# Other step tables and another order of the first loads in a fused attention and expert-adapter kernel

### Which function is being tuned?

```python
x = hidden_states                                  # (2, 1024, 512), float32
xn = (x - mean(x)) / sqrt(var(x) + 1e-5)           # layer norm over the last axis

# attention: 32 query heads, 8 key/value groups, head size 128, causal
q, k, v = xn @ Wq + bq, xn @ Wk + bk, xn @ Wv + bv
q, k = rope(q), rope(k)
probs = softmax(where(causal, q @ k.T / sqrt(128), lowest))
attn = (probs @ v).reshape(B, S, 4096) @ Wo + bo

# adapters: 8 experts of rank 16, gated by a softmax less a threshold
base = xn @ W_base.T + b_base
adapted = softmax(xn @ W_gate.T) - sigmoid(xn @ W_thr.T + b_thr) / 8
weights = adapted * (adapted >= 0)
weights = weights / (sum(weights) or 1)
moe = einsum('nd,erd->ner', xn, A) * weights @ B * 2

out = x + attn + base + moe
```

### What does the change do?

Nearly all step tables get other numbers. No operation is added or removed, and each keeps its shape; one normalization of a tile of x (the second) goes from ScalarE to VectorE. In the first stage the mask's transpose moves from ahead of the second query tile's transpose and the first projection to behind both, its load goes ahead of the identity's and of the first weights', and the second query weights are loaded and copied sooner. In the last group the gate's products, its steps and the last products get other places. The diff, without some tables for weights and low parts:

```diff
-SCORE_AT = (0, 0, 2, 2, 4, 8, 11, 16)
-PROJ_AT = (1, 5, 9, 19)
-V_AT = (3, 14)
-TURN_AT = (9, 10, 14, 21, 23, 24, 24, 26, 28, 31)
-ATTEND_AT = (16, 20, 22, 24, 25, 26, 29, 31, 31, 32)
-OUT_AT = (36, 37, 43, 44)
-MAX_AT = (0, 0, 3, 3, 5, 12, 14, 19)
-NORM_AT = (4, 5, 5, 5, 13, 15, 17, 20)
-CROSS_AT = (2, 7, 14, 22)
-P_LOW_AT = (14, 15, 18, 22, 23, 24, 24, 27, 29, 31)
-EXP_AT = (1, 4, 5, 6, 11, 15, 15, 18)
-P_HIGH_AT = (14, 15, 15, 20, 23, 25, 26, 27, 30, 34)
-LOAD_WQ_AT = (1, 13)
-LOAD_WK_AT = (15,)
-LOAD_WV_AT = (15,)
-LOAD_RESIDUAL_AT = 19
-LOAD_WO_AT = (26, 28, 29, 38)
+SCORE_AT = (0, 0, 3, 3, 5, 8, 10, 15)
+PROJ_AT = (1, 6, 9, 17)
+V_AT = (4, 14)
+TURN_AT = (9, 9, 14, 21, 22, 24, 24, 26, 28, 30)
+ATTEND_AT = (18, 19, 21, 24, 26, 27, 30, 30, 31, 32)
+OUT_AT = (33, 36, 40, 44)
+MAX_AT = (0, 1, 3, 3, 6, 9, 13, 18)
+NORM_AT = (4, 5, 5, 5, 12, 16, 18, 20)
+CROSS_AT = (3, 8, 13, 22)
+P_LOW_AT = (15, 15, 18, 22, 23, 24, 26, 28, 29, 30)
+EXP_AT = (0, 2, 3, 4, 10, 17, 17, 19)
+P_HIGH_AT = (11, 12, 17, 22, 23, 23, 25, 27, 32, 34)
+LOAD_WQ_AT = (0, 7)
+LOAD_WK_AT = (13,)
+LOAD_WV_AT = (18,)
+LOAD_RESIDUAL_AT = 7
+LOAD_WO_AT = (18, 24, 26, 36)
...
-X_TURN_AT = (15, 24, 37, 38, 52, 59, 61, 70, 73, 77)
-FIRST_PROJ_AT = (30, 59, 65, 92)
-FIRST_V_AT = (68, 91)
-STATS_AT = (0, 0, 1, 4, 17, 30, 44, 56)
-X_LOW_AT = (0, 3, 55, 59, 60, 60, 79, 82, 87, 87)
-FIRST_CROSS_AT = (42, 64, 80, 90)
-X_NORM_AT = (10, 10, 13, 21, 46, 53, 53, 53)
-X_NORM_BY = (ACT_NORM, ACT_NORM, ACT_NORM, ACT_NORM, ACT_NORM, ACT_NORM, ACT_NORM, ACT_NORM)
-X_HIGH_AT = (0, 1, 21, 37, 42, 46, 49, 76, 79, 81)
-FIRST_HIGH_AT = (5, 37, 14, 47, 89, 92)
-FIRST_ROT_HIGH_AT = (48, 73, 83, 96)
-FIRST_V_HIGH_AT = (78, 90)
-VARIANCE_AT = (0, 15, 40, 62)
-FIRST_ROOT_AT = (0, 11, 27, 52)
-ROOT_AT = (0, 30, 55, 71)
-FIRST_LOW_AT = (0, 13, 0, 17, 71, 90)
-FIRST_ROTATE_AT = (6, 19, 51, 89)
-MASK_TURN_AT = 23
-FIRST_ROT_LOW_AT = (40, 40, 62, 90)
+X_TURN_AT = (12, 23, 33, 39, 45, 55, 57, 79, 81, 85)
+FIRST_PROJ_AT = (24, 52, 68, 94)
+FIRST_V_AT = (76, 85)
+STATS_AT = (0, 0, 5, 7, 20, 24, 50, 51)
+X_LOW_AT = (0, 0, 45, 45, 47, 49, 77, 77, 81, 87)
+FIRST_CROSS_AT = (32, 75, 75, 90)
+X_NORM_AT = (3, 5, 12, 33, 38, 53, 57, 59)
+X_NORM_BY = (ACT_NORM, DVE_NORM, ACT_NORM, ACT_NORM, ACT_NORM, ACT_NORM, ACT_NORM, ACT_NORM)
+X_HIGH_AT = (0, 0, 28, 33, 33, 42, 52, 61, 72, 75)
+FIRST_HIGH_AT = (0, 37, 9, 51, 84, 92)
+FIRST_ROT_HIGH_AT = (58, 75, 88, 96)
+FIRST_V_HIGH_AT = (72, 93)
+VARIANCE_AT = (0, 7, 29, 63)
+FIRST_ROOT_AT = (0, 8, 24, 57)
+ROOT_AT = (0, 26, 45, 73)
+FIRST_LOW_AT = (0, 4, 3, 22, 75, 86)
+FIRST_ROTATE_AT = (13, 52, 63, 77)
+MASK_TURN_AT = 31
+FIRST_ROT_LOW_AT = (40, 64, 64, 81)
...
-GATE_AT = (3, 6)
-BASE_AT = (10, 17)
-GTURN_AT = 19
-GATE_COPY_AT = (7, 7)
-GATE_MAX_AT = 6
-GATING_AT = 13
-GATED_AT = 19
-LAST_WQ_AT = (16, 21)
-RESIDUAL_AT = 20
-LAST_OUT_AT = (33, 39)
+GATE_AT = (5, 5)
+BASE_AT = (10, 14)
+GTURN_AT = 18
+GATE_COPY_AT = (6, 9)
+GATE_MAX_AT = 7
+GATING_AT = 11
+GATED_AT = 20
+LAST_WQ_AT = (11, 19)
+RESIDUAL_AT = 23
+LAST_OUT_AT = (34, 47)
...
-FIRST_LOADS = (("xq", 0), ("xq", 1), ("x", 0), ("ident", 0), ("wq0", 0), ("mask", 0), ("wq0", 1),
-               ("x", 1), ("bias", 0), ("x", 2), ("qtable", 0), ("wq", 1), ("wk", 0), ("x", 3),
-               ("wv", 0), ("table", 1), ("bthr", 0), ("table", 0), ("wk", 1), ("wv", 1),
-               ("wq", 2))
+FIRST_LOADS = (("xq", 0), ("xq", 1), ("x", 0), ("mask", 0), ("ident", 0), ("wq0", 0), ("wq0", 1),
+               ("x", 1), ("x", 2), ("bias", 0), ("wq", 1), ("qtable", 0), ("x", 3), ("wk", 0),
+               ("wv", 0), ("table", 1), ("bthr", 0), ("table", 0), ("wk", 1), ("wq", 2),
+               ("wv", 1))
```

More of the change, by code:

```diff
@@ L60 @@
 LAST_WO = 2 * GROUPS + 2
-SCORE_AT = (0, 0, 2, 2, 4, 8, 11, 16)
-PROJ_AT = (1, 5, 9, 19)
-V_AT = (3, 14)
-TURN_AT = (9, 10, 14, 21, 23, 24, 24, 26, 28, 31)
-ATTEND_AT = (16, 20, 22, 24, 25, 26, 29, 31, 31, 32)
-OUT_AT = (36, 37, 43, 44)
-MAX_AT = (0, 0, 3, 3, 5, 12, 14, 19)
-NORM_AT = (4, 5, 5, 5, 13, 15, 17, 20)
-CROSS_AT = (2, 7, 14, 22)
-V_LOW_AT = (5, 19)
-P_LOW_AT = (14, 15, 18, 22, 23, 24, 24, 27, 29, 31)
-CTX_LOW_AT = (23, 37)
-EXP_AT = (1, 4, 5, 6, 11, 15, 15, 18)
-V_HIGH_AT = (6, 17)
-P_HIGH_AT = (14, 15, 15, 20, 23, 25, 26, 27, 30, 34)
@@ L105 @@
-STATS_AT = (0, 0, 1, 4, 17, 30, 44, 56)
-X_LOW_AT = (0, 3, 55, 59, 60, 60, 79, 82, 87, 87)
-FIRST_CROSS_AT = (42, 64, 80, 90)
-FIRST_V_LOW_AT = (83, 93)
-X_NORM_AT = (10, 10, 13, 21, 46, 53, 53, 53)
-X_NORM_BY = (ACT_NORM, ACT_NORM, ACT_NORM, ACT_NORM, ACT_NORM, ACT_NORM, ACT_NORM, ACT_NORM)
-X_HIGH_AT = (0, 1, 21, 37, 42, 46, 49, 76, 79, 81)
-FIRST_HIGH_AT = (5, 37, 14, 47, 89, 92)
-FIRST_ROT_HIGH_AT = (48, 73, 83, 96)
-FIRST_V_HIGH_AT = (78, 90)
-VARIANCE_AT = (0, 15, 40, 62)
-FIRST_ROOT_AT = (0, 11, 27, 52)
@@ L117 @@
-ROOT_AT = (0, 30, 55, 71)
-FIRST_LOW_AT = (0, 13, 0, 17, 71, 90)
-FIRST_ROTATE_AT = (6, 19, 51, 89)
-MASK_TURN_AT = 23
+SCORE_AT = (0, 0, 3, 3, 5, 8, 10, 15)
[7 more added lines that the diff above has]
+CROSS_AT = (3, 8, 13, 22)
+V_LOW_AT = (6, 19)
+P_LOW_AT = (15, 15, 18, 22, 23, 24, 26, 28, 29, 30)
@@ new lines @@
+CTX_LOW_AT = (23, 35)
+EXP_AT = (0, 2, 3, 4, 10, 17, 17, 19)
+V_HIGH_AT = (5, 17)
+P_HIGH_AT = (11, 12, 17, 22, 23, 23, 25, 27, 32, 34)
+CTX_HIGH_AT = (22, 34)
+ROT_HIGH_AT = (9, 10, 18, 25)
+WO_HIGH_AT = (25, 28, 36, 42)
+WQ_HIGH_AT = (9, 12)
+WK_HIGH_AT = (21,)
+WV_HIGH_AT = (17,)
+ROTATE_AT = (1, 4, 10, 19)
+ROT_LOW_AT = (8, 9, 15, 23)
+WO_LOW_AT = (27, 33, 37, 41)
+WQ_LOW_AT = (1, 11)
+WK_LOW_AT = (19,)
+WV_LOW_AT = (19,)
+LOAD_WQ_AT = (0, 7)
+LOAD_WK_AT = (13,)
+LOAD_WV_AT = (18,)
+LOAD_RESIDUAL_AT = 7
@@ new lines @@
+LOAD_WO_AT = (18, 24, 26, 36)
[5 more added lines that the diff above has]
+FIRST_CROSS_AT = (32, 75, 75, 90)
+FIRST_V_LOW_AT = (88, 92)
+X_NORM_AT = (3, 5, 12, 33, 38, 53, 57, 59)
+X_NORM_BY = (ACT_NORM, DVE_NORM, ACT_NORM, ACT_NORM, ACT_NORM, ACT_NORM, ACT_NORM, ACT_NORM)
+X_HIGH_AT = (0, 0, 28, 33, 33, 42, 52, 61, 72, 75)
+FIRST_HIGH_AT = (0, 37, 9, 51, 84, 92)
```

### Where does the old version spend its time?

How to read it: one execution, slowest core, us unless ns; L and a number is a source line. 1 busy time by engine, 2 the same in 40 slices (tenths; PEclk the granted TensorE clock), 3 DMA queues, 4 the chain that set the end, 5 groups by cost and what they waited for, 6 DMA issues and landing times.

```text
span 353.0 us, 5948 instructions; the slowest of 8 cores (351.5 to 353.0 us)
## 1 busy us (share of the span) xinstructions
PE 336.0 (95%) x2113; PEld 303.3 (86%) x2113; DVE 267.8 (76%) x589; ACT 189.7 (54%) x378; POOL 199.7 (57%) x136
## 2 busy tenths in 40 slices
PE   0699998999999999999999999999999999999996
PEld 0689988898989898898989998998989998898884
DVE  3879689987896878686876878686977878667552
ACT  2586445636644645645544646645544746565550
POOL 0358677545773387817682477817681467833650
PEclk9999999999999999999999999999999999999999
DMA  7946102050440040051340040051230042007501
GB/s 170 325 110 216 63 0 89 2 175 7 148 121 0 2 145 6 0 181 32 116 121 0 3 149 3 0 180 52 98 119 2 2 149 91 29 2 205 95 0 59
DMA packets 12972, 28.84 MB, mean 82 GB/s; under 512 B 1552, under 2 KB 1808, under 8 KB 12944
## 3 DMA queue, kind: packets, MB, share of 16 engines
q1 hardware_dynamic: 12944, 28.47, 26.3%
HBM read 27.94 MB, written 0.52 MB: 81 GB/s over the span
## 4 chain that ended last, share of the span: by engine, by line
PE 90%; DVE 5%; DMA 2%; issue 1%; SPq 1%; POOL 0%; ACT 0%; DVEq 0%
PE ring L1036 13%; PE ring L1040 12%; PE ring L1032 12%; PE ring L1149 9%; PE attended L1040 5%; PE attended L1036 5%; PE summed_out L1032 5%; PE attended L1032 5%; PE summed_out L1040 5%; PE summed_out L1036 5%; PE scores L1032 5%; PE scores L1040 5%; PE scores L1036 5%; DMA crossed<-in_masks 2%; DVE crossed L835 2%; DVE rot L832 1%
## 5 line engine op out<-in xcount | busy, mean ns | idle before, releaser
L623 ACT ACTIVATE probT<-ring 128x512 fp32r<-128x512 f32 (+1 forms) x80 | 42.8, 546 | 68.4 <-PE ring L1149 67.8
L875 DVE TENSOR_TENSOR probT<-ring,probT 128x512 fp32r<-128x512 f32 (+1 forms) x80 | 49.9, 632 | 24.9 <-ACT probT L623 24.7
L570 POOL TENSOR_TENSOR rot<-rot,crossed 128x512 f32<-128x512 f32 x31 | 42.2, 1362 | 34.1 <-DVE crossed L835 34.1
L712 ACT ACTIVATE prob<-prob,row_max 128x128 f32<-128x128 f32 (+3 forms) x64 | 49.2, 769 | 18.5 <-DVE row_max L861 18.4
L541 POOL TENSOR_TENSOR wq_parts<-wq_raw,wq_parts 128x1024 fp32r<-128x1024 f32 x15 | 37.3, 2486 | 31.9 <-ACT wq_parts L623 31.9
L861 DVE CUSTOM_DVE_ANT_0 prob<-scores,mask 128x128 f32<-128x128 f32 (+3 forms) x64 | 47.1, 754 | 5.2 <-PE scores L1040 4.5
L541 POOL TENSOR_TENSOR wo_parts<-wo_raw,wo_parts 128x512 fp32r<-128x512 f32 x28 | 36.5, 1306 | 25.3 <-ACT wo_parts L623 25.3
L869 DVE TENSOR_SCALAR prob<-prob,row_inv 128x128 f32<-128x128 f32 (+3 forms) x64 | 43.6, 681 | 2.3
L1149 PE MATMUL ring<-ident,prob 128*128 128x128 f32 x288 | 42.1, 273 | 0.0
L1149 PEld LDWEIGHTS ring<-ident,prob 128*128 128x128 f32 x288 | 33.9, 140 | 3.6
L1032 PE MATMUL scores<-kT,qT 128*128 128x512 f32 (+3 forms) x96 | 34.8, 362 | 0.5 <-DVE row_max L861 0.5
(11 more groups left out here) (149 smaller groups left out, 789.8 us busy)
## 6 DMA issues: line engine op xcount, KB each, us to landing
wq_raw<-in_wq SPq DMA_DIRECT2D x14, 512.0 KB, 4.5
wo_raw<-in_wo SPq DMA_DIRECT2D x28, 256.0 KB, 3.4
prob<-in_x SPq DMA_DIRECT2D x4, 512.0 KB, 9.0
wk_raw<-in_wk SPq DMA_DIRECT2D x8, 256.0 KB, 3.3
wv_raw<-in_wv SPq DMA_DIRECT2D x4, 512.0 KB, 5.7
cos_sin<-in_tables SPq DMA_DIRECT2D x2, 512.0 KB, 7.2
wq_raw<-in_wbase SPq DMA_DIRECT2D x2, 512.0 KB, 4.2
wq_raw<-in_wo SPq DMA_DIRECT2D x2, 512.0 KB, 4.4
```

Source lines behind the costliest of these rows:

```text
L623: return act.activation(to, source, ACT.Copy)
L712: act.activation(prob_row(t), prob_row(t), ACT.Exp, bias=row_max[:, t:t + 1], scale=-1.0, accum_out=row_sum[:, t:t + 1]).then_inc(exp_done, 1)
L875: dve.tensor_tensor(probT[:, c % PARTS, LO, 0:n], bank("pt", c)[:, 0:n], probT[:, c % PARTS, HI, 0:n].bitcast(f32), ALU.subtract)\
```

### How long did it take before?

| | us |
|---|---|
| median of 3 runs | 355.43 (355.12 to 355.47) |
| the profiled execution | 354.9 |
| its span on the slowest core | 353.0 (all cores: 351.5 to 353.0) |
| TensorE busy | 336.0 (95%) |
| VectorE busy | 267.8 (76%) |
| GpSimd busy | 199.7 (57%) |
| ScalarE busy | 189.7 (54%) |

### What was predicted before the run?

The prediction took the kernel to be bound by TensorE wherever it runs steadily. Its terms, 0.6 + 0.3 = 0.9 us, brought 355.4 to 354.5 us, with a range of 352.8 to 356.7 us.

### What happened to the run time?

About level: a run takes 0.36% less time than it did.

| | before | after |
|---|---|---|
| median, same chip | 355.45 us (354.93 to 355.58, 6 runs) | 353.78 us (353.57 to 354.28, 6 runs) |
| spans of the cores, profiled execution | 351.5 to 353.0 us | 350.3 to 352.0 us |
| TensorE busy | 336.0 us | 334.9 us |
| VectorE busy | 267.8 us | 277.5 us |

The ratio is 0.9964, with a 95% interval from 0.9954 to 0.9974: the kernel became 0.9 to 1.6 us faster.

What follows compares the result with a forecast made beforehand.

Steps and rivals of the forecast that it cites:

- The groups: Eight groups behind the first stage: reordering their tables removes no product, so nothing was expected.
- The mask's term: First stage: with the mask transpose behind the first projection, that projection was to start about 0.6 us sooner.
- The rest of the first stage: 20 to 30 and 50 to 70 us: sooner second query weights and one normalization moved to VectorE, credited 0.3 us net.
- The way to the other side: Eight groups: nearly full VectorE delays work, a ring bank frees late, 0.2 us each, giving 356.8 us; slower: chance 0.23.

### Why was the prediction right in its direction and size, and wrong in its parts?

The prediction said 354.5 us where 355.4 stood before, 0.9 us less: 0.6 us from the mask's transpose moved behind the first projection, 0.3 us from all the rest of the first stage, nothing from the groups (the eight groups of heads behind the first stage). Measured were 353.78 us, by the ratio 0.9 to 1.6 us less. That the sum came out so near is in part luck: its parts were worth something else.

**The main cause** of the gain is that TensorE no longer waits for the mask between the two query tiles, together with one move on VectorE: the low part of the second query tile is made ahead of the statistics of the third x tile. With just these two numbers changed in the old kernel, the mean span fell from 352.48 to 351.44 us; the whole change gives 351.33. The cause is a joint one. The transpose moved alone gave 0.33 us (352.14 against 352.47), the low part moved alone none (352.92 against 352.79), and the changed kernel with its low part put back behind the statistics, and so behind a normalization too, took 355.33 us, no faster than the kernel before.

What counts is when the second part of the first projection, the first to need that low part, begins. It began at 14.56 us in the kernel before, at 14.12 with the transpose moved alone, at 13.61 with both numbers and at 13.62 in the changed kernel (means over the undisturbed cores of one trace each): 0.44 and 0.95 us sooner, where the spans fell by 0.33 and 1.04 us. With the low part put back it began at 14.81 us.

**The groups, nothing: right to about 0.2 us.** Their new tables were expected to bring nothing, since TensorE is busy for all 40.00 us from 110 to 150 us. With all of them undone the mean span was 351.38 against 351.33 us. From the first score to the last product it takes 311.17 us before and 311.02 after on the mean, and 311.19 us or more with the groups undone in the changed kernel.

**The mask's term, 0.6 us: its mechanism was half of the cause.** The prediction read that ScalarE stood idle 0.66 us for the second tile on the slowest core, and took this as the sooner start of the first projection, with the rest of the removed wait going into a longer wait for the weights. The start came 0.94 us sooner on the mean of the cores, as other cores had stood idle for up to 1.37 us, and the wait for the weights did grow, from 1.30 to 1.65 us on the mean. But the step from there to the end of the kernel failed: a start is worth nothing if the next part has to wait. The projection has a high part, a part with the low half of the queries and a part with the low half of the weights. With the transpose moved alone the first part started on one core at 12.38 us and the second only at 14.14, waiting 0.57 us for VectorE, which had stood idle for a late load at the head of its stream. So the term taken by itself was worth 0.33 us, and with the low part 1.04. The prediction never asked when the second operand of the sooner product would be there; VectorE's new order supplied it, and was not named.

The page "TensorE: Matmul & The Clock Gate" of the Trainium skill (section "Architectural detail: the array is 16× 32×32, not 1× 128×128") states that ScalarE and VectorE are strict FIFO. The trace of the run with the transpose moved alone agrees: VectorE idled 0.94 us, up to 12.80 us, in front of an instruction that waited for a load, while the operand of the low part behind it was there from 11.73 us on.

**The rest of the first stage, 0.3 us: not shown.** It was credited to TensorE's idle time from 20 to 30 and from 50 to 70 us. The second stretch lies in the first group: the first score starts at 37.92 us, and TensorE's idle 1.07 us there is one wait for VectorE that both kernels have (busy for 18.93 of 20 us in both). With the two numbers alone the mean span was 351.44 us, with the new loads besides 351.60, and on the same chip with every table changed but the mask's transpose ahead again 351.16. So the other tables seem to give 0.3 to 0.4 us together, but about 0.2 us of it lies behind the first score, and what is left for the first stage is within the scatter. Its new steps do bring the last projection of the first stage 1.78 us forward (33.39 against 35.17 us). But VectorE's last low parts are ready only 0.38 us sooner on the mean (34.84 against 35.22 us), and 0.7 us is given back there. The prediction had named a nearly full VectorE as the danger; it took back part of the gain, in the first stage, and did not turn it.

**The way to the other side: did not show.** The prediction feared a bank of the ring that comes free late, at 0.2 us in each of eight groups. The groups became no longer: 311.02 us against 311.17. Its figure of 356.8 us also does not follow from its own terms: 355.4 and eight times 0.2 are 357.0 us, and either lies above the range, which ended at 356.7.

**The loads: a substitute for one part, a need for another.** The new loads alone gave 0.67 us in the old kernel (351.80 against 352.47), since the mask then lands before it is asked for; in the changed kernel the mask's transpose can go back ahead of the second tile at no loss (353.64 us). With the old order of the loads put back into the changed kernel it lost 0.7 us (352.00 against 351.33): some of it is a wait of 0.5 us on two of four cores for the next group's query weights, which the new steps copy sooner and the old order loads last. How the rest divides is left open.

### What carries over to other kernels?

When a wait is taken out ahead of a product, follow every operand of that product's later parts too, up to the engine that makes it; in a split product like this one the low parts come last and from another engine, and if they don't move along, the wait only changes its name. On an engine that works in order, an instruction that waits for a load should not stand ahead of a short one that the critical engine needs next. And a wait can often be removed at either end, by asking later or by loading sooner: test each alone before crediting both.

### What did the runs show of the hardware?

TensorE does not run at one pace from its start, and this blurs what the waits cost. In the first projection each part has four products of 256 columns. Timeline of the changed kernel, core 4:

```profile
14.19 1.05 PE L1036 MATMUL ring<-xqT,wq_parts 128*128 128x256 f32 x4
15.05 1.05 PE L1040 MATMUL ring<-xqT,wq_parts 128*128 128x256 f32 x4
15.90 0.78 PE L1032 MATMUL ring<-xqT,wq_parts 128*128 128x256 f32 x4
16.51 0.64 PE L1036 MATMUL ring<-xqT,wq_parts 128*128 128x256 f32 x4
16.99 0.64 PE L1040 MATMUL ring<-xqT,wq_parts 128*128 128x256 f32 x4
17.47 0.27 PE L1263 MATMUL ring<-ident,crossed 128*128 128x128 f32 x1
```

A part takes 0.86 us at first and 0.48 us later, that is 1,024 columns at 1.2 GHz (0.85 us) and then at near the upper level of 2.4 GHz (0.43 us), though the profile's granted clock reads 1.00 for all of this stretch. In the kernel before, three of eight cores ran the last part of this projection at the faster pace; in the changed one five of eight; in the changed kernel with the low part late, where TensorE stood idle for about 1 us or more inside the projection, none of eight. That may be why the first score came 1.87 us later there than in the changed kernel (38.73 against 36.86 us on the mean), where the longer distance between its first two parts is 1.32 us. One trace each does not show it: the changed kernel with its mask's transpose ahead again was as fast (353.64 us) with three of eight. Each part run at the slow pace costs 0.37 us. This and the unequal start of the first projection (12.90 to 13.98 us) are why cores of one execution reach their first score up to 1.6 us apart (37.09 to 38.69 us before).

The page "TensorE: Matmul & The Clock Gate" of the Trainium skill (section "What you observe") describes a stream of products that doubles its pace after a while of sustained work, at a point that differs from run to run. These traces agree as to the doubling and the scatter: 0.86 against 0.48 us a part, and cores that differ by up to two parts or more.
